# The last reduction of a two-layer recurrent block: TensorE sums five of seven terms, GpSimd leaves the epilogue

## The chip, the cores and the metric

The kernel runs on one core of a Trainium2 chip. The metric is the device time of one execution in microseconds (us); the median of three runs of the kernel before is 491.83 us (490.74 to 495.84). The engines are TensorE (PE in the profile; its weight loads are PEld), VectorE (DVE), ScalarE (ACT), GpSimd (POOL) and the sync engine (SP), which here only starts transfers.

## What is computed

Two layers act on x of 4 x 256 tokens and 256 features, in float32. Each layer takes a layer norm xn, a mixing branch s and a gate g, and returns x + s * silu(ffn(xn)). In the second layer the feed-forward part is a mixture of 64 experts, six for each token, plus a shared expert:

```
y   = sum over the 6 chosen experts of weight * expert(xn)     # zero where the expert was full
ffn = y + shared_swiglu(xn)
out = x + mixed * silu(ffn)            # mixed is the attention branch
```

Only these last two lines are touched by the change: for each token a sum of seven rows of 256 numbers (six expert results and the shared one), a SiLU, a product and a sum.

## The kernel before

The 1024 tokens lie as 8 tiles of 128 (one token to a partition). Layer 0, the attention of layer 1, the routing and the shared expert come first. Then 32 pairs of experts run through a loop of eight turns of four pairs (`turns`, L309): TensorE multiplies, ScalarE and VectorE make the activations, and GpSimd scatters each expert's weighted rows with an indirect DMA (L500) into a DRAM tensor `parts`. That tensor has six regions, one for each rank of an expert in a token's choice, zeroed at the start, so that a token whose expert was full finds zeros.

When the last scatter has landed, GpSimd's last increment of `s_added` (L521) lets SP go past L418, and SP issues eight loads, one for each tile of tokens, 128 x 6 x 256 float32 (768 KB) each, into the SBUF tile `parts` (L421), with a semaphore for each tile. What follows is the epilogue. Its order is written out by hand, in four quarters of two tiles each:

- VectorE (L1177 to L1188) waits for a tile, adds its rank regions 3 to 5 onto 0 to 2 in one instruction of 128 x 768 (L1180), and then adds the three sums one after the other onto `shared` in three instructions of 128 x 512 for the quarter (L1182). The last of them raises `s_fin`.
- ScalarE applies SiLU to the quarter in place (L660) and raises `s_gate1`.
- VectorE multiplies with `mixed` (`finish`, L1171), one quarter late: the product of quarter i stands behind the sums of quarter i + 1.
- GpSimd adds the product onto `x_sb` for the first three quarters (L537); VectorE does so itself for the last (L1174).
- SP stores each quarter (L427) and waits for the four stores.

The program ends with a barrier of all engines, which is no line of the kernel: the profile lists it as L73 of a helper. Each engine drains there, that is, lets its own queue run empty, and then meets the others.

TensorE has no work in the epilogue. `ps` is the PSUM tensor of 8 banks, 128 x 512 float32 each; `ident` is a 128 x 128 identity in float32 which TensorE uses earlier for transposes. One float32 matmul of the program stands in the profile as two records of matrix work and two of weight loads.

Of the kernel before, what the change touches and what calls it, by code (L numbers as in the profile page):

```python
# [20 lines left out]
ALU = mybir.AluOpType  # L21
# [3 lines left out]
B, S, D = 4, 256, 256  # L25
N = B * S
NT = N // P
# [18 lines left out]
TOPK = 6  # L46
# [9 lines left out]
UNROLL = 4  # L56
TURNS = PAIRS // UNROLL
QUARTERS = 4
FAR = 65536.0


# [8 lines left out]
def program(nc, x_d, wqkv_d, wout_d, lut_d, gidx_d, uidx_d, didx_d, wq_d, wk_d, wv_d, wo_d,  # L70
            gate_d, wgu_d, wda_d, wdc_d, shg_d, shu_d, shd_d, out_d, stage=2):
    ctx = ExitStack()
    with ctx:  # L73
        def sb(name, shape, dt=F32):
            return ctx.enter_context(nc.sbuf_tensor(name, shape, dt))

        def sem(name):
            return ctx.enter_context(nc.semaphore(name))

        ps = ctx.enter_context(nc.psum_tensor("ps", [P, 8, 512], F32))  # L80


        x_sb = sb("x_sb", [P, NT, D])
# [20 lines left out]
        mixed = A[:, 0:2048].rearrange("p (t d) -> p t d", t=NT)  # L104
        shared = A[:, 2048:4096].rearrange("p (t d) -> p t d", t=NT)
# [43 lines left out]
        parts = R[:, 0:NT * TOPK * D].rearrange("p (t k d) -> p t k d", t=NT, k=TOPK)  # L149
# [27 lines left out]
        ident = sb("ident", [P, P])  # L177
# [84 lines left out]
        s_part = [sem(f"s_part{t}") for t in range(NT)]  # L262
        s_fin = sem("s_fin")
        s_gate1 = sem("s_gate1")
        s_mul = sem("s_mul")
        s_res = sem("s_res")
        s_res_last = sem("s_res_last")
        s_out = sem("s_out")

        x_t = x_d.rearrange("b (t p) d -> p (b t) d", p=P)  # L270
# [38 lines left out]
        def turns(eng, body):  # L309

            with eng.Fori(0, TURNS - 1) as i:
                body(i * UNROLL, i, False)
            body((TURNS - 1) * UNROLL, TURNS - 1, True)
# [21 lines left out]
        def linker(eng, s):  # L335

            n = [0]

            def link(ins):
                n[0] += 1  # L340
                ins.then_inc(s, 1)
                eng.wait_ge(s, n[0])
            return link

        @block.sync
        def _(sp):
# [71 lines left out]
            sp.wait_ge(s_added, PAIRS + 4)  # L418
            quarter = [slice(2 * i, 2 * i + 2) for i in range(QUARTERS)]
            for t in range(NT):  # L420
                sp.dma_start(parts[:, t], parts_t[:, t]).then_inc(s_part[t], 16)  # L421
            for i in range(QUARTERS):
                if i < QUARTERS - 1:
                    sp.wait_ge(s_res, i + 1)
                else:
                    sp.wait_ge(s_res_last, 1)
                sp.dma_start(out_t[:, quarter[i]], x_sb[:, quarter[i]]).then_inc(s_out, 16)  # L427
            sp.wait_ge(s_out, 16 * QUARTERS)

        @block.gpsimd  # L430
        def _(pool):
            link = linker(pool, s_pool)
# [8 lines left out]
            if stage:  # L441
# [7 lines left out]
                          allow_small_or_imprecise_dtypes=True)  # L449
                pool.iota(token[:], pattern=[[P, NT], [N, TOPK]], base=-int(FAR), channel_multiplier=1,  # L450
                          allow_small_or_imprecise_dtypes=True).then_inc(s_cst1, 1)
# [10 lines left out]
            for k in range(LUT):  # L462
                for i in range(PIECES):
                    ins = pool.tensor_scalar(diag[:, k, i], ident_b[:], lut_p[:, i, k:k + 1], None, ALU.mult)  # L464
# [15 lines left out]
            for t in range(NT):  # L480
# [3 lines left out]
                for k in range(TOPK):  # L484
                    n = t * TOPK + k
# [45 lines left out]

            pool.sem_inc(s_added, 4)
            turns(pool, body)
            for i in range(QUARTERS - 1):
                ts = slice(2 * i, 2 * i + 2)
                pool.wait_ge(s_mul, i + 1)
                pool.tensor_tensor(x_sb[:, ts], x_sb[:, ts], parts[:, ts, 0], ALU.add).then_inc(s_res, 1)  # L537

        @block.scalar
        def _(act):  # L540
# [115 lines left out]
            turns(act, body)  # L656
            for i in range(QUARTERS):
                act.wait_ge(s_fin, i + 1)
# [4 lines left out]
        def _(pe):  # L663
# [209 lines left out]

            turns(pe, body)

        @block.vector
        def _(dve):
            link = linker(dve, s_dve)
# [106 lines left out]
            for hf in range(NH):  # L985
                for c in range(DC):
                    v, w = k_sb[:, c, half[hf]], kv_sb[:, c, half[hf]]
# [66 lines left out]
            def address(hf):  # L1054
# [6 lines left out]
                at = place[:, ts]  # L1061
                link(dve.tensor_scalar(at, pos, float(CAP), FAR, ALU.is_ge, ALU.mult))
                link(dve.tensor_tensor(at, at, pos, ALU.add))
# [19 lines left out]
            for i in range(2 * UNROLL):  # L1083
                ins = dve.tensor_tensor_scan(nth[:, i:E:2 * UNROLL], many[:, i:E:2 * UNROLL], many[:, i:E:2 * UNROLL], 0.0, ALU.add, ALU.bypass)
# [11 lines left out]
            for n in range(B):  # L1096
                dve.wait_ge(s_fa, first_score + n + 1)
                link(dve.reciprocal(asum[:, n], asum[:, n]))
                for c in range(DC):
                    ins = dve.tensor_scalar(attn[:, n, c], attn[:, n, c], asum[:, n, c:c + 1], None, ALU.mult)  # L1100
# [14 lines left out]
            def take_slots(u, uses, n, added, full):  # L1115
                b = u % 2
                for e in (1, 0):
                    def take(first, rest):
# [9 lines left out]
                        for j, m in ((0, first), (1, rest)):  # L1128
                            if m:
                                dve.tensor_scalar(target[0:m, u, e, j:j + 1], xe[0:m, u, e, j, D:D + 1], FAR, None,  # L1130
                                                  ALU.add)
# [36 lines left out]
            def finish(i):  # L1168
                ts = quarter[i]
                dve.wait_ge(s_gate1, i + 1)  # L1170
                dve.tensor_tensor(parts[:, ts, 0], shared[:, ts], mixed[:, ts], ALU.mult).then_inc(s_mul, 1)  # L1171
                if i == QUARTERS - 1:
                    dve.wait_ge(s_mul, QUARTERS)
                    dve.tensor_tensor(x_sb[:, ts], x_sb[:, ts], parts[:, ts, 0], ALU.add).then_inc(s_res_last, 1)  # L1174

            half_k = TOPK // 2
            for i, ts in enumerate(quarter):  # L1177
                for t in range(2 * i, 2 * i + 2):
                    dve.wait_ge(s_part[t], 16)
                    link(dve.tensor_tensor(parts[:, t, 0:half_k], parts[:, t, 0:half_k], parts[:, t, half_k:TOPK], ALU.add))  # L1180
                for k in range(half_k):
                    ins = dve.tensor_tensor(shared[:, ts], shared[:, ts], parts[:, ts, k], ALU.add)  # L1182
                    if k < half_k - 1:
                        link(ins)
                ins.then_inc(s_fin, 1)
                if i > 0:
                    finish(i - 1)
            finish(QUARTERS - 1)  # L1188


# [32 lines left out]
```

## Time and profile before

| what | value |
|---|---|
| median of three runs | 491.83 us |
| profiled execution, its own time | 490.21 us |
| span, first to last instruction of the profiled execution | 488.4 us |
| mean granted TensorE clock | 0.936 of full speed |
| busy share of PE, DVE, ACT, POOL | 83%, 56%, 29%, 43% |
| epilogue, from the first load's issue to the end of the span | 453.9 to 488.4 us |

Engine times are counted from the start of the span. A group of instructions is written as line, engine, operation, output tile <- input tiles, shapes, count, busy time, mean duration in ns, and idle time before it with what ended that idle time. A chain of waits is the sequence of work that ended last, followed back from the last instruction. In rows on stretches of time the engines stand in the order PE, PEld, DVE, ACT, POOL, each with its busy time in us and, in brackets, its count of instructions; after them come the granted TensorE clock as a share of full speed, the busy share of the DMA engines and the GB/s that they moved.

### The profile page before, as it was taken

To read this page: it belongs to the slowest core of one execution; us is meant where nothing else is said; L and a number is where in the kernel's file an instruction comes from. 1 tells how busy PE (TensorE), PEld (TensorE's weight loads), DVE (VectorE), ACT (ScalarE), POOL (GpSimd) and SP (SyncE) were. 2 spreads that over 40 slices of the span, in tenths; PEclk is the share of its full clock that TensorE was granted. 3 is DMA by queue.
4 is the path that set the end of the run, shared out by engine and by line. 5 is a ranking of instruction groups with operands and counts; after the bars stand their busy time and mean duration, and the time that the engine had idled before them with its cause. 6 is when DMAs were issued, how large, how long until landed. Compare 5 with 4: busy or idle time off the path is not lost.

```text
span 488.4 us, 8916 instructions
## 1 busy us (share of the span) xinstructions
PE 405.5 (83%) x1971; PEld 287.4 (59%) x1975; DVE 274.9 (56%) x667; ACT 142.8 (29%) x290; POOL 208.1 (43%) x216
## 2 busy tenths in 40 slices
PE   1999985999896899699948999999999999995000
PEld 1544332433674746347837888899889888883000
DVE  5999999999993799812101333333334323330395
ACT  1860020111001491411202443444344333432010
POOL 8999910003612007777700425342534343424021
PEclk9999998899999899899978999999999999999555
DMA  7999997000301002322231898899789957911791
GB/s 273 353 343 342 384 365 202 0 0 1 117 0 59 1 0 87 110 95 91 78 103 46 264 272 261 297 291 304 231 253 311 309 190 245 294 37 48 245 292 64
DMA packets 51548, 88.65 MB, mean 182 GB/s; under 512 B 6604, under 2 KB 30916, under 8 KB 51520
## 3 DMA queue, kind: packets, MB, share of 16 engines
q1 hardware_dynamic: 45520, 76.78, 49.5%
q0 software_dynamic: 5856, 11.54, 6.9%
q8 instruction: 12, 0.20, 0.2%
q14 instruction: 16, 0.13, 0.1%
q10 hardware_dynamic: 144, 0.01, 0.0%
HBM read 56.75 MB, written 35.73 MB: 189 GB/s over the span
## 4 chain that ended last, share of the span: by engine, by line
PE 55%; DVE 21%; POOL 9%; issue 8%; DMA 4%; POOLq 1%; ACT 1%; SPq 1%; ACTq 0%; DVEq 0%
PE ps L849 19%; POOL slots L486 8%; DVE W L941 8%; PE ps L867 8%; PE ps L868 7%; PE ps L716 5%; PE ps L683 4%; PE ps L704 4%; PE ps L762 4%; DVE R L940 2%; DMA R<-parts 2%; PE ps L724 1%; PE ps L668 1%; DVE R L1180 1%; DVE A L1182 1%
## 5 line engine op out<-in xcount | busy, mean ns | idle before, releaser
L500 POOL DMA_INDIRECT parts<-H,target x79 | 76.1, 963 | 128.2 <-ACT H L648 83.1
L849 PE MATMUL ps<-A,ring 128*112 128x128 f32 (+3 forms) x768 | 102.0, 290 | 2.4 <-issue 2.3
L849 PEld LDWEIGHTS ps<-A,ring 128*112 128x112 f32 (+1 forms) x768 | 97.4, 184 | 9.2 <-issue 8.0
L1152 DVE TENSOR_TENSOR H<-ps,L 64x128 f32<-64x128 f32 (+1 forms) x64 | 19.8, 309 | 120.2 <-ACT L L637 119.9
L486 POOL DMA_INDIRECT slots<-R,addr_u x48 | 48.2, 1004 | 39.9 <-issue 39.9
L464 POOL TENSOR_SCALAR R<-ident_b,lut_p 128x128 bf16<-128x128 bf16 x48 | 55.6, 1176 | 0.1
L941 DVE SCALAR_TENSOR_TENSOR W<-R,lut,W 128x1024 f32<-128x1024 bf16 (+1 forms) x45 | 53.6, 1191 | 0.0
L648 ACT ACTIVATE H<-ps,weight 128x256 f32<-128x256 f32 (+1 forms) x79 | 35.6, 470 | 54.8 <-PE ps L868 52.0
L704 PE MATMUL ps<-xT,W 128*128 128x512 f32 (+1 forms) x96 | 44.6, 621 | 8.4 <-DVE H L909 6.8
L867 PE MATMUL ps<-ring,L 112*128 112x256 f32 (+1 forms) x158 | 48.5, 388 | 0.2 <-DVE L L1155 0.2
L868 PE MATMUL ps<-ring,H 128*128 128x256 f32 (+1 forms) x158 | 47.1, 379 | 0.0
L637 ACT ACTIVATE L<-ps 112x256 f32<-112x256 f32 (+1 forms) x64 | 26.0, 408 | 51.0 <-PE ps L849 48.2
L704 PEld LDWEIGHTS ps<-xT,W 128*128 128x128 f32 (+1 forms) x96 | 17.5, 187 | 35.2 <-issue 33.1
L692 PE MATMUL ps<-R 128*128 128x512 bf16 x141 | 32.1, 380 | 1.3 <-DVE R L920 1.0
L868 PEld LDWEIGHTS ps<-ring,H 128*128 128x128 f32 (+1 forms) x158 | 28.4, 180 | 5.8
L470 POOL TENSOR_TENSOR A<-A 128x512 f32<-128x512 f32 x4 | 5.3, 1336 | 58.2 <-DVE A L957 58.2
L867 PEld LDWEIGHTS ps<-ring,L 112*128 112x128 f32 (+1 forms) x158 | 24.2, 179 | 8.8 <-issue 6.5
L762 PE MATMUL ps<-ident,A 128*128 128x128 f32 x158 | 23.2, 278 | 6.2 <-DMA A<-slots 6.2
L807 PE MATMUL ps<-xT,W 128*128 128x512 f32 (+1 forms) x48 | 22.5, 630 | 4.1 <-ACT L L608 4.1
L692 PEld LDWEIGHTS ps<-R 128*128 128x128 bf16 x144 | 13.5, 98 | 20.1 <-DVE R L920 4.5
L716 PE MATMUL ps<-W,H 128*128 128x256 f32 (+1 forms) x96 | 23.9, 395 | 1.4 <-DVE H L909 1.4
L1121 DVE COPY A<-ps 128x256 f32<-128x256 f32 (+1 forms) x32 | 14.9, 466 | 15.6 <-PE ps L762 15.1
(151 smaller groups left out, 522.9 us busy)
## 6 DMA issues: line engine op xcount, KB each, us to landing
ring<-in_wgu SPq DMA_DIRECT2D x32, 704.0 KB, 4.6
slots<-zeros SPq DMA_DIRECT2D x1, 12384.0 KB, 46.8
A<-slots SPq DMA_DIRECT2D x64, 129.0 KB, 3.1
ring<-in_wda SPq DMA_DIRECT2D x32, 224.0 KB, 4.8
parts<-zeros SPq DMA_DIRECT2D x1, 6144.0 KB, 59.6
R<-parts SPq DMA_DIRECT2D x8, 768.0 KB, 10.0
ring<-in_wdc SPq DMA_DIRECT2D x32, 128.0 KB, 5.1
parts<-H,target POOLq DMA_INDIRECT x79, 5.0
```

The costliest lines, as they stand in the source:

```text
L464: ins = pool.tensor_scalar(diag[:, k, i], ident_b[:], lut_p[:, i, k:k + 1], None, ALU.mult)
L486: pool.indirect_dma_start(out=slots, out_offset=bass.IndirectOffsetOnAxis(ap=addr_u[:, n:n + 1], axis=0), in_=rows[:, t, k], in_offset=Non ...
L500: pool.indirect_dma_start(out=parts_d, in_=ye[0:m, u, e, j], out_offset=bass.IndirectOffsetOnAxis(ap=target[0:m, u, e, j:j + 1], axis=0), ...
L648: ins = act.activation(ye[0:m, u, e, j], ps[0:m, 6 + e, j * D:(j + 1) * D], ACT.Copy, scale=weight[0:m, u, e, j:j + 1])
L692: mm = pe.matmul(ps[:, n], diag[:, k, i], dmask[:, k % 3, n * 512:(n + 1) * 512], start=k == 0 and i == 0, stop=k == LUT - 1 and i == PIEC ...
L704: mm = pe.matmul(ps[0:m, 2 * (j % 2) + g], wgu0[:, g, c, f * P:f * P + m], xT[:, c, half[hf]], start=c == 0, stop=c == DC - 1)
L716: mm = pe.matmul(ps[:, 4 + t // 2, t % 2 * D:(t % 2 + 1) * D], h0[0:m, f, t * P:(t + 1) * P], wd0[0:m, f], start=f == 0, stop=f == FT - 1)
L762: mm = pe.transpose(ps[:, e, lo:lo + P], xe[:, u, e, j, c * P:(c + 1) * P], ident[:])
L849: mm = pe.matmul(out, rgu[u][:, e, c, lo:lo + m], xeT[:, b, e, c, 0:n], start=c == 0, stop=c == DC - 1)
L867: pe.matmul(out, ha[0:FA, b, e, slot], rda[u][0:FA, e], start=True, stop=False)
L868: mm = pe.matmul(out, hc[:, b, e, slot], rdc[u], start=False, stop=True)
L941: ins = dve.scalar_tensor_tensor(acc, mask(k), lut[:, k:k + 1], acc, ALU.mult, ALU.add)
```

## The change

TensorE gets the first share of the sum. For each tile it waits for that tile's load and issues five float32 matmuls with `ident` as the stationary operand and 256 moving columns each: `shared` and the rank regions 0 to 3, accumulated in half a PSUM bank, one bank for a quarter. VectorE adds the rank regions 4 and 5 of a quarter in one instruction of 128 x 512, finishes the quarter before, waits for TensorE's two tiles and adds its own sum to the PSUM result, writing `shared`. The product and the sum onto `x_sb` are both VectorE's, for all quarters. GpSimd's loop and two semaphores go; SP's waits become four alike.

```
+BY_PE = TOPK - 2
 ...
             for i in range(QUARTERS):
-                if i < QUARTERS - 1:
-                    sp.wait_ge(s_res, i + 1)
-                else:
-                    sp.wait_ge(s_res_last, 1)
+                sp.wait_ge(s_res, i + 1)
                 sp.dma_start(out_t[:, quarter[i]], x_sb[:, quarter[i]]).then_inc(s_out, 16)
 ...
             turns(pool, body)
-            for i in range(QUARTERS - 1):
-                ts = slice(2 * i, 2 * i + 2)
-                pool.wait_ge(s_mul, i + 1)
-                pool.tensor_tensor(x_sb[:, ts], x_sb[:, ts], parts[:, ts, 0], ALU.add).then_inc(s_res, 1)
 ...
             turns(pe, body)
+            for t in range(NT):
+                pe.wait_ge(s_part[t], 16)
+                for n, v in enumerate([shared[:, t]] + [parts[:, t, k] for k in range(BY_PE)]):
+                    mm = pe.matmul(ps[:, t // 2, t % 2 * D:(t % 2 + 1) * D], ident[:], v, start=n == 0, stop=n == BY_PE)
+                mm.then_inc(s_sum, 1)
 ...
             def finish(i):
                 ts = quarter[i]
                 dve.wait_ge(s_gate1, i + 1)
-                dve.tensor_tensor(parts[:, ts, 0], shared[:, ts], mixed[:, ts], ALU.mult).then_inc(s_mul, 1)
-                if i == QUARTERS - 1:
-                    dve.wait_ge(s_mul, QUARTERS)
-                    dve.tensor_tensor(x_sb[:, ts], x_sb[:, ts], parts[:, ts, 0], ALU.add).then_inc(s_res_last, 1)
-
-            half_k = TOPK // 2
+                link(dve.tensor_tensor(parts[:, ts, 0], shared[:, ts], mixed[:, ts], ALU.mult))
+                dve.tensor_tensor(x_sb[:, ts], x_sb[:, ts], parts[:, ts, 0], ALU.add).then_inc(s_res, 1)
+
             for i, ts in enumerate(quarter):
                 for t in range(2 * i, 2 * i + 2):
                     dve.wait_ge(s_part[t], 16)
-                    link(dve.tensor_tensor(parts[:, t, 0:half_k], parts[:, t, 0:half_k], parts[:, t, half_k:TOPK], ALU.add))
-                for k in range(half_k):
-                    ins = dve.tensor_tensor(shared[:, ts], shared[:, ts], parts[:, ts, k], ALU.add)
-                    if k < half_k - 1:
-                        link(ins)
-                ins.then_inc(s_fin, 1)
+                link(dve.tensor_tensor(parts[:, ts, BY_PE], parts[:, ts, BY_PE], parts[:, ts, BY_PE + 1], ALU.add))
                 if i > 0:
                     finish(i - 1)
+                dve.wait_ge(s_sum, 2 * (i + 1))
+                dve.tensor_tensor(shared[:, ts], ps[:, i].rearrange("p (t d) -> p t d", t=2), parts[:, ts, BY_PE],
+                                  ALU.add).then_inc(s_fin, 1)
             finish(QUARTERS - 1)
```

## Rows read from the trace of the kernel before

**Rows 1.** The page, busy tenths and TensorE clock in 40 slices of the span.

```profile
PE   1999985999896899699948999999999999995000
PEclk9999998899999899899978999999999999999555
```

**Rows 2.** Chain of waits in the epilogue: start us, duration us, what.

```profile
455.54 9.72 DMA R<-parts
...
470.00 1.91 DVE R L1180
...
479.70 0.64 ACT A L660
480.36 1.80 DVE R L1171
482.19 0.69 DVE x_sb L1174
```

**Rows 3.** Instructions in order of time, 449 to 489 us: start us, us, instruction.

```profile
458.56 0.96 DVE L1180 TENSOR_TENSOR R<-R 128x768 f32<-128x768 f32 x1 [13.67 <-DMA R<-parts]
...
480.34 1.26 POOL L537 TENSOR_TENSOR x_sb<-x_sb,R 128x512 f32<-128x512 f32 x1 [3.67 <-DVE R L1171]
```

**Rows 4.** Groups of instructions by line and shape, 449 to 489 us.

```profile
L1182 DVE TENSOR_TENSOR A<-A,R 128x512 f32<-128x512 f32 x12 | 8.3, 692 | 0.4
...
L660 ACT ACTIVATE A<-A 128x512 f32<-128x512 f32 x4 | 2.5, 630 | 31.2 <-DVE A L1182 31.2
```

**Rows 5.** Instructions of L1180 and L1171: ns min/median/max, first and last start.

```profile
L1180 DVE TENSOR_TENSOR R<-R x8: 950/959/1900, 458.6 to 475.6; 128x768 f32<-128x768 f32 x8
...
L1171 DVE TENSOR_TENSOR R<-A x4: 684/684/1794, 468.4 to 480.4; 128x512 f32<-128x512 f32 x4
```

**Rows 6.** Issue of the loads (L421); time to landing of the stores (L427).

```profile
L421 SPq DMA_DIRECT2D R<-parts x8: 392/1862/2172, 453.9 to 463.8; - x8
...
DMA to landing us min/median/max: 2.1/2.2/4.3
```

**Rows 7.** Stretches at the loads' end: us, busy by engine, clock, DMA share, GB/s.

```profile
473.00:474.00 1.00, 0.00 (x0) 0.00 (x0) 0.96 (x3) 0.00 (x0) 0.00 (x0) 0.50 1.08 357
474.00:475.00 1.00, 0.00 (x0) 0.00 (x0) 1.00 (x3) 0.63 (x1) 0.24 (x1) 0.50 0.19 64
```

**Rows 8.** Chain of waits at the loop's end: a full-size float32 matmul at full clock.

```profile
437.50 0.43 PE ps L867 x2
```

**Rows 9.** Stretches, columns as in Rows 7 (PE first): clock at TensorE's restarts; idle before epilogue.

```profile
83.72:88.00 4.28, 4.28 (x5) 1.81 (x6) 4.18 (x8) 0.00 (x0) 0.00 (x0) 0.50 0.00 0
159.90:163.05 3.15, 3.09 (x15) 3.06 (x16) 2.87 (x9) 0.59 (x1) 0.00 (x0) 0.50 0.00 0
...
449.90:458.50 8.60, 0.00 (x0) 0.00 (x0) 0.00 (x0) 0.00 (x0) 0.00 (x0) 0.50 0.41 130
```

**Rows 10.** VectorE with one operand in PSUM, whole kernel, by shape.

```profile
L909 DVE TENSOR_TENSOR H<-ps,L 128x512 f32<-128x512 f32 x10 | 6.8, 684 | 0.7 <-ACT L L569 0.6
```

**Rows 11.** The barrier at the end (L73 of a helper): ns min/median/max, first and last start.

```profile
L73 POOLq EVENT_SEMAPHORE  x2: 17/17/17, 488.2 to 488.3; - x2
L73 PEldq DRAIN  x1: 1177/1177/1177, 444.9 to 444.9; - x1
...
L73 POOLq DRAIN  x1: 7857/7857/7857, 480.3 to 480.3; - x1
L73 DVEq DRAIN  x1: 730/730/730, 482.2 to 482.2; - x1
...
L73 SPq DRAIN  x1: 13/13/13, 485.2 to 485.2; - x1
```

**Rows 12.** SP's own waits, 449 to 489 us: us, times, longest.

```profile
SPq L73 <- PEq L73: 3.1, 1, 3.1
```

**Rows 13.** TensorE under full DMA load (columns as in Rows 7); its longest unexplained wait.

```profile
14.00:69.00 55.00, 53.74 (x190) 22.83 (x192) 53.45 (x71) 17.87 (x31) 48.87 (x38) 1.00 1.06 363
...
PE ps L849 <- issue: 2.3, 2, 2.1
```

More of the change, by code:

```diff
@@ L264, in program @@
         s_gate1 = sem("s_gate1")
-        s_mul = sem("s_mul")
+        s_sum = sem("s_sum")
         s_res = sem("s_res")
-        s_res_last = sem("s_res_last")
         s_out = sem("s_out")
```

## The prediction

> **What bounds the kernel now.** I read the page's slices first, for where TensorE stops: it is idle in the last three slices, at half clock in them [rows 1]. So a change to the epilogue is judged in the epilogue alone. The chain of waits says what orders it: the loads first, then VectorE, and from 470.0 us on VectorE's own instructions, with one SiLU and one product between the last sum and the last addition [rows 2]. VectorE starts at 458.56, when the first tile lands, and ends at 482.19 + 0.69 = 482.88 [rows 2, 3]. The loads are not the late part: they move 357 GB/s up to 474.0 and then 64 GB/s for a last microsecond, so they are done at about 474.2 [rows 7], 8.7 us before VectorE.
>
> Then I read the durations. A 128 x 768 sum takes 0.95 us at best and 1.90 at worst, the product 0.68 and 1.79 [rows 5]; the long ones in the chain begin where a GpSimd addition begins (product 480.36, GpSimd 480.34) [rows 2, 3]. VectorE pays for GpSimd's help by about 1 us each time.
>
> Last, the end. The last addition is over at 482.88, a store lands in 2.2 us [rows 6], and SP's drain stands at 485.2, yet the barrier passes only at 488.2 [rows 11]. SP's last wait is put down to TensorE's queue [rows 12], but that drained at 444.9 + 1.18 = 446.1. The late one is GpSimd: its drain starts at 480.3, lasts 7.86 us, and ends at 488.2, where its two semaphore instructions follow at once [rows 11]. So **the end has two branches**: VectorE and the store, ready at 485.2, and GpSimd's last addition with its drain, ready at 488.2. The chain of waits does not show the second.
>
> **The change, part by part.**
>
> *TensorE's sum.* 8 tiles x 5 matmuls = 40. A float32 matmul of 256 columns at full clock takes 0.43 us (two records back to back) [rows 8]: 17.2 us. At half clock the trace has five records of 512 columns in 4.28 us, 0.86 each [rows 9], so 0.43 for 256 columns and 0.86 for a matmul. TensorE has then been idle at half clock for 8.6 us or more [rows 9] and starts so. Five times in this trace it restarts at 1.2 GHz; the rise to 2.4 GHz comes between 3.15 and 4.28 us after the restart (the shortest and the longest stand in [rows 9]). I take the middle, 3.7 us, which costs half of itself, 1.85 us. A tile lands each 2.25 us (786 KB at 350 GB/s) and takes 4.3 us at half clock, so TensorE falls behind at once and does not pause again. It starts at 458.6, with the first tile, as VectorE does now, and ends at 458.6 + 17.2 + 1.85 = 477.65. Bounds: not before the last load and one tile at full clock, 474.2 + 2.15 = 476.35; with a rise after twice the longest delay, 8.6 us, at 480.1.
>
> *VectorE.* Eight sums of 128 x 768 and twelve of 128 x 512 go; per quarter one of 128 x 512 (0.69) [rows 4], one with a PSUM operand (0.68, from the same shape at L909) [rows 10], a product (0.68) [rows 5] and an addition (0.69) come: 2.7 us per quarter, where TensorE needs 4.3. VectorE is off the path except at the end. Behind its new wait on TensorE's two tiles stand the next quarter's sum and this quarter's product; both need data that come later than what is waited for, or that very result, so nothing is held up. Quarter 2 is finished before TensorE's last tile.
>
> *The last quarter.* Handover 0.1, sum 0.68, SiLU 0.63 [rows 4], product 0.68, addition 0.69, three handovers of some 0.03 (the gaps in [rows 2]): 2.9 us, so 480.55 against 482.88, 2.3 us earlier. I price the product undisturbed, since GpSimd is silent; if the long ones have another cause, 1.1 us come back.
>
> *Transfers.* SP's issues stay eight loads and four stores in the same order, and GpSimd's queue loses only its epilogue. Stores 0 and 1 are issued earlier, now both before the loads end: one more store of 256 KB in their traffic delays the last tile by at most 0.75 us, to 475.0, and TensorE reaches that tile at 477.65 - 2.15 = 475.5. That cover is thin: if the clock rises at once, it is gone and the 0.75 us count. The last store is alone and lands 2.2 us after its issue, at 482.8; SP drains at 482.9.
>
> *GpSimd's end.* Its drain cannot be made shorter by anything here, but it now stands behind its last loop increment, just before the loads' first issue at 453.9 [rows 6], and would be over at 453.9 + 7.9 = 461.8, 21 us before SP's. Bounds: a gain of 3.0 us (485.2 to 488.2) if the drain is GpSimd's own, none if the barrier takes this long for another reason. I take the gain, because the other drains shown follow their own engine: VectorE's 0.73 us covers its last addition of 0.69, SP's takes 13 ns [rows 11].
> The Trainium skill speaks against it: "VectorE: DVE Perf Modes", section "The DRAIN you can't avoid", says that the drains before and after a kernel are about 12 ns on all five engines. By that page nothing is won behind the store and the sum ends at 489.5 us instead of 486.5. SP's 13 ns agree with it; GpSimd's 7857 ns do not.
>
> *Sum.* The program's end is SP's drain plus the 0.2 us from 488.2 to 488.4: 483.1 against 488.4, **5.3 us less** (2.3 from VectorE, 3.0 from GpSimd). Against the profiled execution's 490.2 us that is 484.9; its time is 1.6 us under the median shown, and I take the difference from the median: 491.8 - 5.3 = 486.5 us.
>
> **Rivals.**
>
> *The end keeps its 3 us.* The barrier passes 3 us after the store whatever GpSimd does. For it: GpSimd's last addition was over at 480.34 + 1.26 = 481.6 [rows 3], so 6.6 us of the drain cover no recorded instruction. Against it: the drains, as above. Time 489.5 us.
>
> *TensorE keeps pace with the loads.* The clock rises within about 1 us. TensorE then ends at 476.35 and not at 477.65: 485.2 us. Against it: none of the five restarts was quicker than 3.15 us.
>
> *The clock stays at 1.2 GHz* (slower). 40 x 0.86 = 34.4 us, TensorE ends at 493.0, the last addition at 495.9, the program at 498.4, 10 us later than now: 501.9 us. For it: half clock in the last three slices, and TensorE starts after a long pause. Against it: five rises in five restarts. It decides from a rise 14.3 us after the restart on (3.7 + 2 x 5.3), or 8.3 us if the end also keeps its 3 us.
> The Trainium skill, "TensorE: Matmul & The Clock Gate", section "Seeing it yourself", reports a clock stuck at a throttled level for over 50 us. No stretch of this trace shows that.
>
> *The new code arrives late.* TensorE's 40 matmuls are new instructions, to be loaded while the parts fill the DMA engines. Price: the longest wait of TensorE that no other engine explains, 2.1 us [rows 13], so 488.6 us. Against it: in 55 us with the DMA engines full it was busy for 53.7 [rows 13], and it has 12 us of idleness before to fetch in. More than 2.1 us no row shows.
>
> **How the numbers follow.** Forecast 0.58, the end that keeps its 3 us 0.20, pace with the loads 0.10, late code 0.06, clock that stays 0.06. Predicted 486.5 us. The range takes in 485.2 below and 489.5 above, a late rise of the clock (2.45 us) on the forecast, 489.0, or partly on the 489.5, and the spread of runs (the lowest is 1.1 us under the median): 484.4 to 491.2 us; what it leaves out is the clock that stays and outlying runs. About 1% (4.9 us) is what a measurement of this kernel can tell from no change; it lies at 486.9, just above the forecast. Of the forecast's 0.58 some 0.36 fall under it, of the pace with the loads nearly all: faster 0.46. Same takes the rest of the forecast, the kept end and the late code: 0.46. Slower: the clock that stays, and 0.02 for what I do not see, 0.08.
>
> **What would show it.** In the changed profile: a GpSimd drain that starts near 454 and ends by 462 (right) or ends with the program (the first rival); matmuls of 0.86 us and then 0.43, with the clock rising 3 to 4.5 us after 458.6; TensorE without a gap up to about 477.7; sums on VectorE of 0.69 us with none near 1.9; a last addition near 480.5 and a span near 483. The prediction is wrong if TensorE waits for tiles, if it is not the last to finish, or if the span ends more than 1 us after SP's drain.

## The result and the profile after

The changed kernel takes 486.43 us (median of 22 runs, 485.28 to 491.17) against 491.26 us for the kernel before (22 runs, 489.69 to 496.25); the ratio is 0.9906, 95% interval 0.9883 to 0.9929. The forecast was 486.5 us. The profiled execution takes 485.75 us, its span is 484.0 us. In both kernels a few executions (5 of 22 before, 4 of 22 after) took some 4 us longer than the rest, so the medians are compared.

The chain of waits of the changed kernel, from the last load on (start us, duration us, what):

```profile
454.15 4.76 DMA R<-parts
458.91 0.04 issue
458.96 19.70 PE ps L872 x80
478.67 0.70 DVE A L1180
479.40 0.64 ACT A L653
480.06 0.70 DVE R L1170
480.79 0.69 DVE x_sb L1171
```

TensorE's 80 records (40 matmuls) are one piece without a gap, where VectorE's sums stood before [rows 2]. The last addition ends at 481.48.

The barrier, L74 now (duration in ns min/median/max, first and last start). L73 before and L74 here are a line of the kernel after all, and not of a helper: both are `with ctx:`, whose end closes the program.

```profile
L74 POOLq EVENT_SEMAPHORE  x2: 17/17/17, 483.9 to 483.9; - x2
L74 POOLq DRAIN  x1: 6532/6532/6532, 454.2 to 454.2; - x1
L74 PEldq DRAIN  x1: 3612/3612/3612, 475.1 to 475.1; - x1
...
L74 DVEq DRAIN  x1: 730/730/730, 480.8 to 480.8; - x1
...
L74 SPq DRAIN  x1: 13/13/13, 483.8 to 483.8; - x1
```

GpSimd's drain starts at 454.2 and is over at 460.7, while the tiles still load. Nothing waits any more between SP's drain (483.8) and the end (484.0); before, it was 3 us [rows 11].

TensorE's clock, in two stretches (busy us of PE, PEld, DVE, ACT, POOL, then clock, DMA share, GB/s):

```profile
458.96:463.36 4.40, 4.40 (x10) 3.54 (x11) 0.69 (x1) 0.00 (x0) 0.00 (x0) 0.50 1.10 348
...
463.40:478.67 15.27, 15.24 (x71) 13.11 (x69) 8.12 (x12) 1.89 (x3) 0.00 (x0) 1.00 0.88 282
```

Half clock for 4.40 us, then full clock to the end of the sums.

VectorE's and ScalarE's groups in the epilogue, by shape:

```profile
L1170 DVE TENSOR_TENSOR R<-A 128x512 f32<-128x512 f32 x4 | 2.8, 693 | 1.1 <-ACT A L653 1.0
L1171 DVE TENSOR_TENSOR x_sb<-x_sb,R 128x512 f32<-128x512 f32 x4 | 2.8, 692 | 0.1
L1180 DVE TENSOR_TENSOR A<-ps,R 128x512 f32<-128x512 f32 x4 | 2.8, 692 | 8.1 <-PE ps L872 8.1
L1176 DVE TENSOR_TENSOR R<-R 128x512 f32<-128x512 f32 x4 | 2.7, 686 | 16.2 <-DMA R<-parts 16.1
```

Nothing is stretched any more (compare [rows 5]), and VectorE waits for TensorE, 8.1 us in all. The operand in PSUM costs nothing measurable: 692 ns against 686 to 693 ns for the instructions without one.

The start of the epilogue wanders by a microsecond from execution to execution (the first load is issued at 453.93 before and at 454.15 here), so below **the epilogue** means the time from SP's first load to the end of the span: 34.5 us before, 29.85 us after, a difference of 4.6. To the end of the last addition it is 28.95 and 27.33. How far such a figure from one execution can be trusted is seen where nothing changed for TensorE and VectorE: the changed kernel and the two runs with a late GpSimd below have 27.33, 27.38 and 27.25 us to the last addition, a spread of 0.13.

### The profile page after: what moved, and what is told of

It is laid out like the page before. It is cut to its first block, busy times and chain, and to the rows that moved or that the text cites. A ratio compares the mean times of both kernels' runs of the same rounds, so it can differ in the third digit from the quotient of the medians.

```text
span 484.0 us, 9071 instructions
## 1 busy us (share of the span) xinstructions
PE 425.3 (88%) x2054; PEld 304.3 (63%) x2055; DVE 263.7 (54%) x658; ACT 142.8 (29%) x290; POOL 203.1 (42%) x213
## 4 chain that ended last, share of the span: by engine, by line
PE 59%; DVE 18%; POOL 9%; issue 8%; DMA 3%; POOLq 1%; ACT 1%; ACTq 1%; SPq 0%; DVEq 0%
PE ps L842 19%; POOL slots L483 8%; DVE W L940 7%; PE ps L860 7%; PE ps L861 7%; PE ps L709 5%; PE ps L676 4%; PE ps L872 4%; PE ps L697 4%; PE ps L755 4%; DVE R L939 2%; PE ps L717 2%; PE ps L661 1%; DVE stats L886 1%; DMA R<-parts 1%
```

## Experiments

Each ran beside the kernel before on one chip; all figures of stages are from one profiled execution each. "Late end" is the time from the first load to the end of the last addition.

**GpSimd's additions to VectorE, TensorE idle.** The kernel before, with the edit below; SP then waits for VectorE's semaphore ahead of every store.

```
-            for i in range(QUARTERS - 1):                     # GpSimd's loop, gone
-                ts = slice(2 * i, 2 * i + 2)
-                pool.wait_ge(s_mul, i + 1)
-                pool.tensor_tensor(x_sb[:, ts], x_sb[:, ts], parts[:, ts, 0], ALU.add).then_inc(s_res, 1)
...
-                if i == QUARTERS - 1:                         # VectorE, finish
-                    dve.wait_ge(s_mul, QUARTERS)
+                if i >= 0:
+                    dve.wait_ge(s_mul, i + 1)
```

> The kernel before with GpSimd's three additions given to VectorE and nothing else changed; TensorE still idle. Theory (the program has two ends, the last store and GpSimd's drain of about 6.5 us, and GpSimd's additions stretch VectorE's): VectorE pays three additions of 0.69 us but its two stretched sums and its stretched product go back to 0.95 and 0.68 us, so its last addition ends near 482.1 instead of 482.9; the drain moves to 454 to 461 us; the span ends 0.2 us after SP's drain, near 484.6: 3.8 us less, a ratio of 0.992. Rival (the end costs 3 us after the store in any case): 0.8 us less, 0.998. Rival (the whole gain is TensorE's): no change or slower by the three additions, 2 us, 1.000 to 1.004.

486.68 us, ratio 0.9899 (0.9844 to 0.9954), epilogue 30.5 us, late end 27.91. From its profile, the barrier and the sums of 128 x 768 (ns min/median/max):

```profile
L73 POOLq DRAIN  x1: 6532/6532/6532, 455.2 to 455.2; - x1
...
L73 SPq DRAIN  x1: 13/13/13, 485.4 to 485.4; - x1
...
L1176 DVE TENSOR_TENSOR R<-R x8: 948/957/959, 459.7 to 477.3; 128x768 f32<-128x768 f32 x8
```

No sum takes 1.9 us any more, the drain is early, and four of the 4.6 us are there without TensorE. The rival that gave all of it to TensorE is out.

**One addition moved.** The same edit for the third quarter alone (`if i >= 2`, GpSimd's loop over two quarters).

> The kernel before with one addition moved, that of the third quarter, from GpSimd to VectorE; GpSimd keeps the first two. Theory (GpSimd's drain begins with its last addition and ends 7.9 us later): that addition now starts near 474.8 us, so the drain ends near 482.6 and is hidden; the last product is no longer stretched (0.68 us for 1.79) but an addition of 0.69 us is new before it, so VectorE ends near 482.5; the span ends near 485.0, 3.4 us less, a ratio of 0.993. Rival (the end costs 3 us after the store in any case): 0.4 us less, 0.999.

487.1 us, ratio 0.9899 (0.9864 to 0.9934), epilogue 31.05 us, late end 28.44. GpSimd's last addition in the timeline (start, duration, what, and the wait ahead of it):

```profile
475.63 1.91 POOL L537 TENSOR_TENSOR x_sb<-x_sb,R 128x512 f32<-128x512 f32 x1 [3.67 <-DVE R L1171]
```

and the barrier's drains:

```profile
L73 POOLq DRAIN  x1: 8500/8500/8500, 475.6 to 475.6; - x1
L73 SPq DRAIN  x1: 13/13/13, 485.6 to 485.6; - x1
```

The drain is over at 484.1, before SP's. 8.50 = 1.91 + 6.59: it is the running addition and 6.5 to 6.6 us more. Moving one addition, 0.69 us long on VectorE, is worth 3.4 us.

**TensorE's sum, GpSimd's additions kept.** The changed kernel with GpSimd's loop, `s_mul` and `s_res_last` put back.

> The changed kernel with GpSimd's three additions kept: TensorE's sum alone. Theory: VectorE has gaps now, so GpSimd's additions overlap few of its instructions and the last addition stays near 481.5; GpSimd's last addition starts near 476.5 and its drain ends 6.5 to 7.9 us after it, at 483.1 to 484.4, about when SP's drain ends (483.8): the span is 484.0 to 484.6, 0 to 0.6 us more than the changed kernel, a ratio of 0.991 to 0.992. Rival (GpSimd's additions stretch VectorE here too): 1 to 2 us more, 0.993 to 0.995.

486.88 us, ratio 0.9912 (0.9874 to 0.995), epilogue 30.6 us, 0.8 more than in the changed kernel where 0 to 0.6 was expected, late end 27.51. GpSimd's additions as a group:

```profile
L539 POOL TENSOR_TENSOR x_sb<-x_sb,R 128x512 f32<-128x512 f32 x3 | 3.8, 1264 | 24.8 <-DVE R L1179 24.8
```

and the two drains:

```profile
L74 POOLq DRAIN  x1: 7855/7855/7855, 476.0 to 476.0; - x1
...
L74 SPq DRAIN  x1: 13/13/13, 483.3 to 483.3; - x1
```

An addition that overlaps no instruction of VectorE takes 1.26 us, not 1.90. The drain ends at 483.9 and sets the end, 0.6 us after SP: TensorE's sum brings the end of GpSimd's work so far forward that its drain nearly hides.

**GpSimd late, with nothing to do.** The changed kernel with `+ pool.wait_ge(s_res, QUARTERS)` behind GpSimd's loop.

> The changed kernel with one wait more: GpSimd, with nothing left to compute, waits for VectorE's last addition before it reaches the barrier. Theory (the drain is GpSimd's own and takes 6.5 us from when GpSimd reaches it): it starts at 481.5, ends at 488.0, and the span is 488.2 us, 4.2 us more than the changed kernel; a ratio of 0.999. Rival (the drain costs 6.5 us only behind real work of GpSimd): the drain is near 0 and the span stays at 484.0, 0.991. Rival (the barrier waits for something else of that length, such as the scatters): 484.0 as well, with a long drain that began earlier.

490.67 us, ratio 0.9992 (0.9958 to 1.0027), epilogue 34.4 us. The drains of GpSimd and SP in its barrier:

```profile
L74 POOLq DRAIN  x1: 6532/6532/6532, 481.7 to 481.7; - x1
L74 SPq DRAIN  x1: 13/13/13, 483.9 to 483.9; - x1
```

The whole gain is gone with one wait, though TensorE and VectorE run as before it (late end 27.4). The drain needs no addition before it to be long. Nor does it shrink when GpSimd first waits: it starts 27.5 us later than in the changed kernel and takes the same 6532 ns, so it is not just a wait for something that runs out by itself. The rival of a barrier that is slow in any case is out.

**Drained twice.** The same, with `+ pool.drain()` ahead of that wait.

> The changed kernel with GpSimd waiting for the last addition, as in the run before with the late GpSimd, but with a drain of its own put ahead of that wait. Theory A (a drain of GpSimd costs 6.5 us each time, whatever lies before it): the first runs from 454 to 461, the second from 481.7 to 488.2, the epilogue is 34.4 us, ratio 0.999. Theory B (the drain pays once for what GpSimd has left open since the loop, the scatters for one): the second is short, the epilogue 29.8 to 30.2 us, ratio 0.991.

486.22 us, ratio 0.9863 (0.9818 to 0.9908), epilogue 29.8 us. GpSimd's two drains, that of the barrier first:

```profile
L74 POOLq DRAIN  x1: 38/38/38, 481.7 to 481.7; - x1
...
L531 POOLq DRAIN  x1: 6532/6532/6532, 454.3 to 454.3; - x1
```

Theory A is out: the second drain takes 38 ns. The 6.5 us are paid once.

Nor are they there from the start. GpSimd also drains once at the beginning of the span, ahead of all its indirect DMAs, and that is short; in the kernel before:

```profile
L1213 POOLq DRAIN  x1: 173/173/173, 0.4 to 0.4; - x1
```

So whatever makes the later drain long comes up between the two.

**One line in the kernel before.** `+ pool.drain()` between GpSimd's loop and its additions.

> The kernel before with one line more: GpSimd drains once between its loop and its three additions; nothing else changes, TensorE stays idle and GpSimd keeps its additions. Theory (the drain of 6.5 us is paid once, for what the loop's scatters leave open): it runs from 454 to 461 while the tiles load and GpSimd waits anyway; the drain at the barrier is then as long as GpSimd's last addition, the end is SP's drain: 3.0 us less, the epilogue (first load's issue to the end of the span) 31.4 us for 34.5, ratio 0.994. Rival (the additions themselves make the late drain long): 34.5 us, 1.000.

488.21 us, ratio 0.9959 (0.9925 to 0.9994), epilogue 31.7 us (a miss of 0.3), late end 29.08. The drains of the barrier, and the added one (L534):

```profile
L73 POOLq DRAIN  x1: 1364/1364/1364, 480.5 to 480.5; - x1
...
L73 SPq DRAIN  x1: 13/13/13, 485.4 to 485.4; - x1
L534 POOLq DRAIN  x1: 6532/6532/6532, 454.0 to 454.0; - x1
```

The late drain takes 1.36 us, 0.1 us more than the addition that runs in it (1.26 us). So 2.8 of the 4.6 us have nothing to do with who adds.

**TensorE kept warm.** The changed kernel with 54 matmuls of `ident` with itself (128 columns) between the loop and the sums, into a free bank; they compute nothing that is used:

```
+            for _ in range(54):
+                pe.matmul(ps[:, 5, 0:P], ident[:], ident[:], start=True, stop=True)
```

> The changed kernel with 54 unused identity matmuls (128 columns, some 0.22 us each at full clock, 11.7 us in all) between the loop and the sums, into a PSUM bank that is free, so that TensorE does not rest before the first tile lands. Theory (the clock costs 2.2 us of TensorE's 19.7; it ran 4.4 us at half clock): all 40 matmuls take 0.43 us, TensorE has caught up with the loads and ends one tile, 2.2 us, after the last landing near 475.0 instead of at 478.7: 1.2 to 1.5 us off the epilogue (first load's issue to the end of the span, 29.8 us in the changed kernel), so 28.3 to 28.6; ratio 0.987 to 0.988. Rival (the clock is not what made it late): 29.8 us as now.

486.21 us, ratio 0.9877 (0.9827 to 0.9926), epilogue 29.75 us: the expectation failed. TensorE's stretch of the sums:

```profile
460.25:478.40 18.15, 18.10 (x80) 14.61 (x80) 9.01 (x14) 1.89 (x3) 0.00 (x0) 1.00 0.90 287
```

and SP's issue of the loads (ns min/median/max), with the time to their landing:

```profile
L421 SPq DMA_DIRECT2D R<-parts x8: 392/2120/3183, 454.0 to 465.5; - x8
...
DMA to landing us min/median/max: 6.2/10.3/11.3
```

The clock is full throughout, and the loads are late: the first lands after 6.2 us (4.8 in the changed kernel) and one issue of SP takes 3.18 us (at most 2.17 there). Two runs asked why.

**Kept warm by fewer, wider matmuls**: 13 of `ident` with 512 columns of `mixed`.

> The changed kernel kept warm as in the run with 54 small unused matmuls, but by 13 unused matmuls of 512 columns (0.86 us each, 11.2 us in all): a quarter of the instructions. In that run the clock was full and every matmul took 0.43 us, yet the first tile landed 6.2 us after its issue and not 4.8, one issue of SP took 3.2 us, and the epilogue stayed at 29.75 us. Theory (the many new instructions had to be loaded over the same DMA engines and delayed the loads): the first tile lands after 4.8 us again and the epilogue is 28.3 to 28.6 us. Rival (a TensorE that is not behind meets the landings, and these are this late in any case): the first tile lands after 4.8 us, the last near 21 us after the first issue, and the epilogue is 28.9 us or more. Rival (matmuls beside the loads delay them): late landings as before, 29.7 us.

485.63 us, ratio 0.9878 (0.9838 to 0.9917), epilogue 28.7 us, between the theory and its first rival. The same two views:

```profile
459.96:478.10 18.14, 17.94 (x80) 14.58 (x80) 8.87 (x13) 1.89 (x3) 0.00 (x0) 1.00 0.99 315
```

```profile
L421 SPq DMA_DIRECT2D R<-parts x8: 392/1938/2172, 455.2 to 465.2; - x8
DMA to landing us min/median/max: 4.8/10.1/10.8
```

**The 54 small ones again.**

> The run with 54 small unused matmuls once more, to see whether its late loads belong to it. Theory (the loading of the new instructions delays the loads): again a first landing some 6 us after the issue, a late issue by SP, and an epilogue of 29.6 to 29.9 us. Rival (chance of one execution): a first landing near 4.8 us and 28.3 to 28.9 us.

486.57 us, ratio 0.9932 (0.9894 to 0.9971), epilogue 30.9 us, where 29.6 to 29.9 was expected: a miss of 1.0. The loads:

```profile
L421 SPq DMA_DIRECT2D R<-parts x8: 392/2115/3381, 453.0 to 464.7; - x8
DMA to landing us min/median/max: 6.3/10.3/11.5
```

The instruction queue q8 from 446 to 475 us (packets, MB, share of the engines' time):

```profile
q8 instruction: 1, 0.02, 0.2%
```

The first stretch of the sums:

```profile
459.39:462.90 3.51, 3.51 (x9) 2.86 (x10) 0.69 (x1) 0.00 (x0) 0.00 (x0) 0.53 1.10 349
```

The late loads belong to the 54: they come both times, with the slow issue and with one transfer of 0.02 MB on the instruction queue q8 (between 456 and 458 us in both) which neither the changed kernel nor the run with 13 has in that stretch. That this transfer delays SP and the loads fits; it is not shown apart from the matmuls' number. The miss goes with another difference: after 2.2 us of rest TensorE began at half clock here, where after 2.0 us in the first run with 54, and 1.5 us in the run with 13, it did not.

**One region fewer on TensorE.** `BY_PE = 3`, one more sum of 128 x 512 for a quarter on VectorE.

> The changed kernel with one region moved from TensorE to VectorE: four matmuls for a tile instead of five, one more sum of 128 x 512 for a quarter on VectorE. Theory (TensorE is the last to finish, at 0.43 us for a matmul): TensorE needs 1.7 us for a tile that lands each 2.25, so the landing bounds it and it ends 1.7 us after 475.0; behind the last landing VectorE has two sums and the finish of the quarter before, 2.8 us, so the last sum starts near 478.0 instead of 478.7: the epilogue is 29.1 us for 29.8, ratio 0.989. Rival (VectorE is what bounds): 0.7 us a quarter more, the epilogue 30.5 us or more.

485.1 us, ratio 0.9856 (0.9803 to 0.9909), epilogue 29.1 us, as expected. TensorE now waits for the last tile:

```profile
475.22 0.70 PE L872 MATMUL ps<-A,ident 128*128 128x256 f32 x2 [0.15 <-DMA R<-parts]
```

**Two fewer** (`BY_PE = 2`), VectorE's sums made as each tile lands:

```
-                for t in range(2 * i, 2 * i + 2):
-                    dve.wait_ge(s_part[t], 16)
-                link(dve.tensor_tensor(parts[:, ts, BY_PE], parts[:, ts, BY_PE], parts[:, ts, BY_PE + 1], ALU.add))
-                if i > 0:
-                    finish(i - 1)
+                for t in range(2 * i, 2 * i + 2):
+                    dve.wait_ge(s_part[t], 16)
+                    link(dve.tensor_tensor(parts[:, t, 2:4], parts[:, t, 2:4], parts[:, t, 4:6], ALU.add))
+                    link(dve.tensor_tensor(parts[:, t, 2], parts[:, t, 2], parts[:, t, 3], ALU.add))
+                    if i > 0 and t % 2 == 0:
+                        finish(i - 1)
```

> Three matmuls for a tile on TensorE (shared and two regions) and the other four regions on VectorE, summed as each tile lands (two instructions a tile), the finish of the quarter before moved between the two tiles. Theory: TensorE keeps pace with the loads even at half clock for most of the time; behind the last landing stand only VectorE's two short sums (1.1 us), against TensorE's three matmuls (1.3 us), and then the same last chain of 2.8 us: the epilogue is 27.6 to 28.0 us for 29.8, ratio 0.985 to 0.987. Rival (VectorE becomes the bound, 4.4 us of instructions a quarter against 4.5 of loads): 28.5 to 29.8 us.

487.14 us, ratio 0.9881 (0.9821 to 0.9942), epilogue 28.2 us, just above the expected stretch. Three of its six times are among the long ones (489.02 to 489.75 us) and three lie from 483.66 to 485.25, so the stage is the figure to compare.

**And the last quarter by tiles.** The same, with tiles 6 and 7 finished and stored each by itself, tile 7's sum in a bank of its own and made before tile 6 is finished:

```
+UNITS = [slice(0, 2), slice(2, 4), slice(4, 6), slice(6, 7), slice(7, 8)]
...
-            for i, ts in enumerate(quarter):
+            for i, ts in enumerate(UNITS):
+                last = i == len(UNITS) - 1
...
-                    if i > 0 and t % 2 == 0:
+                    if i > 0 and t == ts.start and not last:
                         finish(i - 1)
...
+                if last:
+                    finish(i - 1)
-            finish(QUARTERS - 1)
+            finish(len(UNITS) - 1)
```

> The run with three matmuls a tile, with the last quarter taken apart: tiles 6 and 7 are finished and stored each by itself, tile 7's sum in another PSUM bank, five stores for four. Theory: behind the last landing stand 1.1 us of VectorE's two sums, then a chain of instructions of 128 x 256 (0.43 us each on VectorE for 0.69, the SiLU some 0.42 for 0.63): the last addition comes 0.7 to 1.0 us earlier than in that run, the epilogue is 27.2 to 27.5 us for 28.2; ratio 0.984. Rival (the fifth store and the finish of tile 6 take the gain back): 28.2 us or more.

483.75 us, ratio 0.9877 (0.983 to 0.9923), epilogue 27.5 us, late end 25.3: the shortest of all, span 481.0 us.

## Why the prediction was right

*Two ends.* Shown. The step that the chain of waits does not list, GpSimd's drain, was taken at 3.0 us. The one line of drain in the kernel before gives 34.5 - 31.7 = 2.8, the late wait in the changed kernel takes back 34.4 - 29.85 = 4.55. The expected start and end (454 to 462) stand in the profile after (454.2 to 460.7). The 7.86 us seen before were 1.26 us of addition and 6.6 of drain.
The Trainium skill, "VectorE: DVE Perf Modes", section "The DRAIN you can't avoid", has about 12 ns for the boilerplate drains at a kernel's ends on all engines. SP's 13 ns agree; GpSimd's 6532 ns, in its first drain behind the loop, do not, nor do its 38 ns where another had gone before. Whether the page means drains like these is not shown, since the trace has them under a line of the kernel; for this barrier the measurement decides.

*VectorE's instructions.* Right one by one: sum 0.69 with an operand in PSUM, product 0.69, addition 0.69, SiLU 0.63; with the handovers from the end of the matmuls to the end of the last addition 2.8 us for the 2.9 forecast.

*TensorE's sum.* 19.7 us measured, 19.05 forecast. The clock rose 4.40 us after the restart and not 3.7, which costs 0.35 us; that is later than in any of the five restarts that the prediction went by. The rest is 0.3 us of matmuls and handover; and the first tile landed 0.15 us later after its issue. So the late end is 27.33 us and not the 26.6 of the forecast (480.55 - 453.93), and the total 4.6 us in the profiled executions and not 5.3. The medians differ by 4.8. The mechanism holds; the term of 2.3 us for an earlier last addition was too large, 28.95 - 27.33 = 1.6 measured.

*The number.* That 486.43 us lies within 0.1 us of the forecast is luck in part. The forecast took 5.3 us off a median of three runs, 491.83; measured are 4.83 us off a median of 22 runs, 491.26. The base was 0.57 us too high and the saving 0.47 us too large, and the two nearly cancel.

*Whose gain that 1.6 is* the prediction did not ask. Dropping GpSimd alone gives 28.95 - 27.91 = 1.04 of it, because VectorE's stretched instructions go back to their length: the two sums and the product give up some 3.0 us, and three additions of 0.69 us come back. TensorE adds 0.58. Of the 4.65 us of the epilogue, 2.8 are the drain, 1.2 the rest of GpSimd's leaving (31.7 to 30.5), and 0.65 TensorE's sum (30.5 to 29.85). The split depends on the order: TensorE's sum with GpSimd's additions kept gives 34.5 - 30.6 = 3.9, since earlier additions let the drain hide, and GpSimd's leaving then only 0.8. The times of whole runs cannot tell the change from GpSimd's leaving alone (ratios 0.9906 and 0.9899), so the 0.65 rests on one profiled execution of each, against the spread of 0.13 above.

*The rivals.* A barrier that is slow anyway: out, by the two runs with the late GpSimd. TensorE in pace with the loads: it did not keep pace, but with the clock held it was near them, and the 2.2 us that the clock cost TensorE were worth 29.85 - 28.7 = 1.1 at the end (the rival's price was 1.3), since the landings bound it then. A clock that stays low: it rose. Late code: no instruction transfer on q8 and no gap in TensorE's 80 records in the changed kernel; with 216 more instructions the loads did come late, by 1.4 us, for a cause that is not shown; the prediction had priced late code as a stall of TensorE and not as one of the loads.

## What to carry to other kernels

Read the barrier at the end as a second chain: list each engine's drain with its start and length, and ask which one the last event follows. An engine whose drain is long, as GpSimd's is here behind its loop of scatters, should meet it early, while others still work, either by having nothing to do at the end or by one drain of its own before its last, small tasks. And when an engine is taken out of a stage, measure that alone before the engine that replaces it gets the credit.

## What was not expected of the hardware

- GpSimd's first drain after the loop of scatters took 6532 ns in every run but those where another instruction was running in it (7855, 7857, 8500 ns: that instruction and 6.5 to 6.6 us), and 38 ns when repeated; ahead of the loop it took 173 ns. What it works off was not separated here: no kernel without the scatters was run.
- When a GpSimd addition and one of VectorE's two-input instructions overlap, the one that started second is stretched. The addition takes 1.26 us alone, 1.90 where it starts inside a sum of VectorE, and again 1.26 where it starts 0.02 us ahead of the product, which then takes 1.79 for 0.68 [rows 2, 3, 5]. A sum that starts inside an addition takes 1.90 for 0.95. All three additions of the kernel before go so; here the first of them, beside two sums:

```profile
469.01 2.89 DVE L1180 TENSOR_TENSOR R<-R 128x768 f32<-128x768 f32 x2
469.18 1.90 POOL L537 TENSOR_TENSOR x_sb<-x_sb,R 128x512 f32<-128x512 f32 x1 [19.93 <-DVE R L1171]
```

  The first sum keeps its 0.95 us; the addition and the second sum, which starts at 470.00 [rows 2], take 1.90 each. So the prediction's reading that the long instructions begin where an addition begins holds for the product alone; the long sums begin 0.8 us into one.
- TensorE rested 2.0 us in one run and kept full clock, rested 2.2 us in another and started at half clock.
